# A planner for four interleaved streams gets new weights and a lean per kind of part

## The chip, the cores and the metric

The kernel runs on one core of one Trainium2 chip. The metric is the device time of one execution in microseconds (us), lower is better. The core has five engines that work side by side, each through its own queue of instructions in fixed order: PE (TensorE, matrix products), DVE (VectorE), ACT (ScalarE), POOL (GpSimd) and SP (SyncE, here only transfers). They wait for each other on semaphores.

## What is computed

Two decoder layers over x (4 batch entries, 512 tokens, 128 features) and a context of 77 tokens for each entry, all in float32. Every step adds its result to x:

```python
x = x + L0_attn(layernorm(x))        # shift mix, gated scan over time
x = x + L0_xattn(layernorm(x), ctx)  # a1: 16-head causal attention + MLP; a2: 16-head attention to ctx + MLP
x = x + L0_ffn(layernorm(x))         # hidden layer rounded to an 8-bit float
x = x + L1_attn(layernorm(x))        # "gla": gated linear attention, 16 heads of 8
x = x + L1_xattn(layernorm(x), ctx)  # "xa": 16-head attention to ctx
x = x + L1_ffn(layernorm(x))         # "moe": 8 experts, the top 2 gated
```

## The kernel before

**Lanes, passes, halves.** Two batch entries are in work at a time, as lane 0 and lane 1 (`b`); two passes (`it`) cover the four entries. What works on all 512 tokens of an entry is its stream `"m"`: the projections and the 16 steps of the causal attention (`a1`), and the gated linear attention (`gla`). What works on 256 tokens (norms, MLPs, attention to the context, experts) is stream 0 or 1, one for each half. So up to six streams are open at once, three for each lane.

**Parts.** `batch_parts` (from L66) writes an entry's work as a list of parts: stream, tag, engine, a weight in us, the parts that it follows, and the PSUM rooms that it opens. Tags used below: `a1_norm` to `a1_q`, `a1_k`, `a1_v` (norm and projections ahead of a1), and per step of a1 `s` (scores, PE, L770), `m` (row maximum, DVE, L1480), `x` (exponential, ACT, L1234), `i` (reciprocal, DVE, L1484), `g` (scaling, POOL, L1868), `t` (transposes, PE, L778), `e`/`d` (evacuation, ACT L1243, DVE L1496), `v` (values, PE, L791), `o` (DVE, L1505). The attentions to the context have like parts (`s` L927, `t` L934, `e` L1359, `v` L951). `prep`, `prep_c` and `prep_w` prepare weights once, in lane 0's first pass; lane 1's first a1 is held until `prep_w` is done. `ALONE` (near L347) lets one lane at a time be inside a1, and one inside `gla`. Norms are L1607 to L1631 on DVE, L1905 on POOL, L888 on PE, L1317 to L1321 on ACT; MLP and output products are L896 and L908; the experts' are L1060, L1066 and L1068.

**Planner.** `schedule` (near L390) runs while the program is built, not on the chip. Each (lane, stream, engine) has a list of parts in fixed order. The planner looks at the head of each list. A head is open if all parts that it follows are planned, and if a PSUM room is to be had. Its earliest time `start` is the latest of: its predecessors' ends plus a hop of 0.1 or 0.25 us, the room's end plus 0.1 us, and the time at which its engine comes free, plus 1.4 us where ACT has to change its function table. The head with the smallest `start` of all engines is taken, a tie goes to the lane that is behind, and its engine is busy for its weight. The resulting `ORDER` is the order in which `run` writes each engine's instructions, and `SLOTS` the PSUM banks. Weights come from `PLAN`, by kind of part and engine. The order inside one stream on one engine is always that of the list: only the interleaving of streams is chosen.

```python
if best is None or (start, behind) < best[0:2]:
    best = (start, behind, key, fit[1])
```

On the chip nothing of the weights is left. An engine's queue executes in the planned order and waits at each part for its semaphores, whatever stands behind it.

Of the kernel before, what the change touches and what calls it, by code (L numbers as in the profile page):

```python
# [63 lines left out]
    "ck_xa.pool": 1.35, "ctx_norm.act": 0.59, "ctx_norm.dve": 0.345, "ctx_norm.pe": 0.07,  # L64
    "ctx_stats.dve": 0.886, "ctx_stats.pool": 0.414, "ffn.dve": 1.35, "ffn.pe": 0.721, "ffn.pool": 0.756,
    "ffn_hid.act": 0.973, "ffn_hid.pe": 1.212, "ffn_norm.act": 0.232, "ffn_norm.dve": 0.217,  # L66
    "ffn_norm.pe": 0.423, "gla.c.dve": 0.998, "gla.g.pe": 4.21, "gla.q.pool": 1.431, "gla.s.pe": 1.803,
    "gla.u.dve": 1.014, "gla_exp.act": 1.492, "gla_in.act": 0.607, "gla_in.dve": 0.734, "gla_in.pe": 2.404,
    "gla_log.act": 2.112, "gla_log.dve": 0.681, "gla_norm.act": 0.233, "gla_norm.dve": 0.535,
    "gla_norm.pe": 0.328, "gla_out.dve": 0.536, "gla_out.pe": 0.424, "gla_out.pool": 0.866,  # L70
    "gla_ready.dve": 1.991, "gla_rms.act": 1.071, "gla_rms.dve": 2.081, "gla_rms.pe": 0.608,
    "gla_soft.act": 1.011, "gla_sq.act": 0.864, "gla_sq.dve": 0.738, "gla_sq.pe": 2.06, "gla_sum.act": 1.294,
    "in_norm.act": 0.863, "in_norm.dve": 0.443, "in_norm.pe": 0.385, "in_stats.dve": 1.496,
# [1940 lines left out]
```

## Time and profile before

| | us |
|---|---|
| median of 3 runs | 1008.6 |
| lowest and highest of them | 1006.43, 1010.68 |
| the profiled execution's own time | 1008.97 |
| span of its instructions | 1007.2 |

The rest of the table is one execution's profile: PE 86% busy, DVE 72%, ACT 59%, POOL 44%, transfers only in the first tenth. A line number is the kernel's line at which an instruction is issued. "Idle before" is the time for which an engine did nothing ahead of an instruction, and the name behind it what it waited for. The granted clock is that of PE: 1.00 is 2.4 GHz, 0.50 is 1.2 GHz, and a value between is a mixture of the two over the stretch.

### The profile page before, as it was taken

The numbers are of one execution on the slowest core, as the hardware profiler recorded it, in microseconds if no ns is written. First come the engines' busy times: TensorE is split into PE (matmuls) and PEld (weight loads), VectorE is DVE, ScalarE is ACT, GpSimd is POOL, SyncE is SP. The second block draws the span as 40 slices with busy tenths as digits, with TensorE's granted clock in tenths as the row PEclk, the third lists the DMA queues.
The fourth block names the chain that finished last, engine by engine and source line by source line (L and its number), as shares of the span: only waits on it lengthen the run. The fifth ranks groups of instructions, "written<-read, shape, count | busy, mean of one in ns | idle before, by whom it ended". The sixth has DMA issues, their size and how long they took to land.

```text
span 1007.2 us, 17173 instructions
## 1 busy us (share of the span) xinstructions
PE 864.3 (86%) x6266; PEld 576.3 (57%) x6266; DVE 728.7 (72%) x1704; ACT 593.2 (59%) x1218; POOL 440.1 (44%) x457
## 2 busy tenths in 40 slices
PE   1759997989899879888998989899898998879997
PEld 0524555556767733467774445565675784346785
DVE  3756887688786568887647788787778656879752
ACT  1434894878465654365634478689655565446662
POOL 4332566466344215634223355665635321473420
PEclk9968998989999999899977899899899999989996
DMA  6510000000000000000000000000000000000000
GB/s 98 133 31 0 2 2 1 1 1 2 2 1 2 1 1 0 1 1 1 7 1 16 1 1 2 1 1 2 1 1 1 2 2 1 0 0 1 2 1 21
DMA packets 33645, 8.69 MB, mean 9 GB/s; under 512 B 23555, under 2 KB 33179, under 8 KB 33563
## 3 DMA queue, kind: packets, MB, share of 16 engines
q1 hardware_dynamic: 27840, 7.23, 3.4%
q10 hardware_dynamic: 5723, 0.37, 0.4%
q8 instruction: 51, 0.84, 0.4%
q14 instruction: 31, 0.25, 0.1%
HBM read 6.55 MB, written 1.05 MB: 8 GB/s over the span
## 4 chain that ended last, share of the span: by engine, by line
PE 46%; DVE 32%; ACT 9%; issue 7%; POOL 5%; DMA 1%; SPq 1%; DVEq 0%; POOLq 0%; ACTq 0%
PE psum L896 5%; PE psum L770 5%; PE psum L908 5%; PE psum L778 5%; DVE scratch L1623 4%; DVE nmax L1480 4%; PE psum L927 4%; PE psum L934 3%; ACT room_p L1234 3%; DVE stat L1607 3%; PE psum L755 3%; DVE wide_k L1577 2%; PE psum L1068 2%; DVE scratch L1653 2%; DVE sm L1648 2%
## 5 line engine op out<-in xcount | busy, mean ns | idle before, releaser
L1868 POOL TENSOR_TENSOR room_p<-room_p,rrec 128x1024 f32<-128x1024 f32 (+3 forms) x128 | 159.1, 1254 | 130.8 <-DVE rrec L1484 130.0
L1234 ACT ACTIVATE room_p<-psum,nmax 128x512 f32<-128x512 f32 x256 | 173.0, 700 | 31.7 <-DVE nmax L1480 31.3
L1480 DVE TENSOR_REDUCE nmax<-psum 128x2 f32<-128x1024 f32 x128 | 154.1, 1211 | 17.9 <-PE psum L770 17.7
L1905 POOL TENSOR_TENSOR rstd<-var_eps,minus_half 128x2 f32<-128x2 f32 x96 | 67.4, 702 | 224.0 <-DVE var_eps L1618 212.5
L770 PE MATMUL psum<-wide_k,wide_q 32*128 32x512 f32 x512 | 111.3, 670 | 25.3 <-ACT room_p L1234 15.4
L1923 POOL TENSOR_TENSOR scratch<-scratch,sm 128x616 f32<-128x616 f32 x64 | 77.3, 1215 | 95.9 <-DVE sm L1659 95.9
L778 PEld LDWEIGHTS psum<-ident,room_p 128*128 128x128 f32 x640 | 74.8, 149 | 51.2 <-POOL room_p L1868 24.6
L1359 ACT ACTIVATE wide_v<-psum 77x1024 f32<-77x1024 f32 x64 | 64.7, 1017 | 55.6 <-PE psum L934 55.4
L778 PE MATMUL psum<-ident,room_p 128*128 128x128 f32 x640 | 91.2, 292 | 6.5 <-POOL room_p L1868 4.8
L927 PE MATMUL psum<-wide_k,wide_q 128*128 128x308 f32 x256 | 79.1, 440 | 4.5 <-issue 2.4
L934 PE MATMUL psum<-ident,scratch 128*77 128x128 f32 x512 | 69.3, 280 | 4.0 <-DVE scratch L1653 3.4
L770 PEld LDWEIGHTS psum<-wide_k,wide_q 32*128 32x128 f32 x512 | 36.0, 190 | 63.0 <-ACT room_p L1234 32.2
L888 PE MATMUL psum<-ident,scratch 128*128 128x128 f32 x160 | 35.6, 320 | 38.2 <-DVE scratch L1623 38.1
L934 PEld LDWEIGHTS psum<-ident,scratch 128*77 128x77 f32 x512 | 59.3, 151 | 15.8 <-issue 7.6
L1363 ACT ACTIVATE scratch<-scratch 128x616 f32<-128x616 f32 x64 | 45.7, 714 | 34.4 <-DVE scratch L1653 33.8
L1648 DVE TENSOR_REDUCE sm<-psum 128x8 f32<-128x616 f32 x64 | 49.8, 779 | 19.6 <-PE psum L927 19.5
L1892 POOL TENSOR_TENSOR wide_v<-wide_k,wide_q 128x512 f32<-128x512 f32 x32 | 42.3, 1344 | 46.4 <-DVE wide_k L1577 46.2
L927 PEld LDWEIGHTS psum<-wide_k,wide_q 128*128 128x128 f32 x256 | 45.0, 190 | 23.3 <-issue 9.9
L1234 ACT ACTIVATION_READ_ACCUMULATOR room_p<-psum,nmax 128x1 f32 x256 | 56.2, 220 | 0.0
L888 PEld LDWEIGHTS psum<-ident,scratch 128*128 128x128 f32 x160 | 19.4, 155 | 59.8 <-DVE scratch L1623 48.6
L1653 DVE TENSOR_TENSOR scratch<-psum,sm 128x616 f32<-128x616 f32 x64 | 51.2, 800 | 2.2
L1657 DVE TENSOR_REDUCE sm<-scratch 128x8 f32<-128x616 f32 x64 | 49.8, 778 | 0.8 <-ACT scratch L1363 0.8
(262 smaller groups left out, 1785.4 us busy)
## 6 DMA issues: line engine op xcount, KB each, us to landing
x_in<-in_x_dram SPq DMA_DIRECT2D x8, 128.0 KB, 2.2
li_a<-in_L_xattn_a_li_w_dram SPq DMA_DIRECT2D x4, 256.0 KB, 4.4
out_dram<-x SPq DMA_DIRECT2D x8, 128.0 KB, 1.9
wq_a<-in_L_xattn_a_wq_dram SPq DMA_DIRECT2D x2, 256.0 KB, 4.3
wo_a<-in_L_xattn_a_li_w_dram SPq DMA_DIRECT2D x2, 256.0 KB, 4.0
wide_o<-in_L_ffn_w_dram SPq DMA_DIRECT2D x2, 256.0 KB, 4.2
moe_w<-in_L_ffn_w_dram SPq DMA_DIRECT2D x2, 256.0 KB
wk_a<-in_L_xattn_a_wk_dram SPq DMA_DIRECT2D x1, 256.0 KB, 5.9
```

The costliest lines, as they stand in the source:

```text
L770: mk = mm(ps[:, k, :], wide_q[b][r, m, tok(i)], wide_k[b][r, m, :], start=True, stop=True)
L778: m = pe.transpose(ps[:, tok(g)], p_ring[:, n % P_RING, g, tok(j)], ident[:, :])
L927: m = mm(ps[:, k, 0:HG * CK], wide_q[b][:, f, tok(i)], xk_wide[b][:, f].rearrange("p h t -> p (h t)"), start=True, stop=True)
L934: m = pe.transpose(ps[0:CK, k // 4, (k % 4) * P:(k % 4 + 1) * P], xp(b, h, n)[:, k, :], ident[:, :])
L1234: ins = A(p_ring[:, n % P_RING, g, :], ps[:, k, :], ACT.Exp, bias=nmax[b][:, n % 2, g:g + 1], accum_out=rsum[b][:, n % 2, g:g + 1])
L1359: A(xpT(b, h), ps[0:CK].rearrange("p n (h s) -> p (n h) s", h=4), ACT.Copy).then_inc(*free)
L1480: V.tensor_reduce(nmax[b][:, n % 2, 2 * p:2 * p + 2], ps, AX_X, ALU.max, negate=True).then_inc(*by("row_max", n, p))
L1648: V.tensor_reduce(top, s4, AX_X, ALU.max).then_inc(*step())
L1653: V.tensor_tensor(xp(b, h, n).rearrange("p (n h) t -> p n h t", n=2), s4, last(top, CK), ALU.subtract).then_inc(*free)
L1868: G.tensor_tensor(part_p, part_p, last(rrec[b][:, n % 2, 2 * p:2 * p + 2], T - (n % NT) * P), ALU.mult).then_inc(*by("p_scaled", n, p))
L1905: return G.tensor_tensor(dst, src, minus_half[0:src.shape[0], :].to_broadcast([src.shape[0], n]), ALU.pow).then_inc(*by(*tell))
L1923: G.tensor_tensor(xp(b, h, n), xp(b, h, n), last(sm[b][:, 2 * h + n % 2, 2, :], CK), ALU.mult).then_inc(*by("xprobs", t, h, n))
```

## The change

All weights in `PLAN` are new, with two digits after the point; the two keys of `prep_mix` and `prep_mixed`, which no part has, are gone. A new dictionary `LEAN` holds a number from -1 to 1 for each kind of part and engine. The planner adds it to the earliest time when it compares heads; the time at which the part is then booked stays the earliest time. A head with a negative lean is preferred, one with a positive lean is put back. `TABLES` says that `prep` and `prep_mix` need the exponential's table. The parts, their instructions, shapes and buffers stay; their interleaving in each queue and the PSUM banks follow from the plan.

```diff
 PLAN = {
-    "a1.d.dve": 0.683, "a1.e.act": 0.508, "a1.g.0.pool": 1.761, "a1.g.1.pool": 1.856, "a1.g.2.pool": 1.3,
+    "a1.d.dve": 0.67, "a1.e.act": 0.59, "a1.g.0.pool": 1.93, "a1.g.1.pool": 1.31, "a1.g.2.pool": 0.72,
...
-    "in_stats.pool": 0.796, "keys_a2.pool": 2.875, "keys_xa.pool": 2.584, "ln1_norm.dve": 2.163,
+    "in_stats.pool": 0.44, "keys_a2.pool": 3.98, "keys_xa.pool": 4, "ln1_norm.dve": 4.14,
...
+LEAN = {
+    "a1.d.dve": 0.42, "a1.e.act": 0.75, "a1.g.0.pool": -0.84, "a1.g.1.pool": -0.2, "a1.g.2.pool": -1,
+    "a1.g.3.pool": 0.11, "a1.i.dve": 0.08, "a1.m.dve": 0.13, "a1.o.dve": 0.48, "a1.s.pe": 0.1,
+    "a1.t.pe": -0.92, "a1.v.0.pe": 0.94, "a1.v.1.pe": -0.32, "a1.v.2.pe": -0.64, "a1.v.3.pe": 0.44,
+    "a1.x.act": -0.73, "a1_h_norm.act": -1, "a1_h_norm.dve": -0.13, "a1_h_norm.pe": 0.38, "a1_hid.act": 0.34,
...
+    "a1_mlp.pool": 0.77, "a1_norm.act": -0.48, "a1_norm.dve": 0.15, "a1_norm.pe": -1, "a1_out.dve": 0.46,
...
+    "in_norm.act": -0.31, "in_norm.dve": 0.2, "in_norm.pe": 0.01, "in_stats.dve": -1, "in_stats.pool": -0.26,
+    "keys_a2.pool": 0.66, "keys_xa.pool": -0.58, "ln1_norm.dve": 0.39, "ln1_norm.pool": -0.82,
...
+}
...
-TABLES = {"x": EXP, "mix_kv": EXP, "moe_top": EXP, "gla_soft": EXP, "gla_exp": EXP, "gla_log": LN, "gla_rms": ("ln", "exp"),
+TABLES = {"x": EXP, "mix_kv": EXP, "moe_top": EXP, "prep": EXP, "prep_mix": EXP, "gla_soft": EXP, "gla_exp": EXP, "gla_log": LN, "gla_rms": ("ln", "exp"),
...
-            if best is None or (start, behind) < best[0:2]:
-                best = (start, behind, key, fit[1])
+            turn = start + LEAN.get(plan_name(tag, e), 0.0)
+            if best is None or (turn, behind) < best[0:2]:
+                best = (turn, behind, key, fit[1], start)
...
-        start, _, key, names = best
+        _, _, key, names, start = best
```

## Rows read from the trace of the kernel before

**Rows 1.** The page: busy time, share of the span and instructions of each engine.

```profile
PE 864.3 (86%) x6266; PEld 576.3 (57%) x6266; DVE 728.7 (72%) x1704; ACT 593.2 (59%) x1218; POOL 440.1 (44%) x457
```

**Rows 2.** The page: the chain that ended last, by engine.

```profile
PE 46%; DVE 32%; ACT 9%; issue 7%; POOL 5%; DMA 1%; SPq 1%; DVEq 0%; POOLq 0%; ACTq 0%
```

**Rows 3.** Busy time by stretch: columns in the first line, then ten stages.

```profile
core 0: us, PE busy (x) PEld busy (x) DVE busy (x) ACT busy (x) POOL busy (x), PEclk, DMA share, GB/s
0.00:87.16 87.16, 46.79 (x167) 25.40 (x167) 47.57 (x160) 24.86 (x53) 30.76 (x63) 0.88 0.40 76
87.16:163.05 75.89, 66.76 (x651) 41.59 (x650) 61.92 (x113) 56.57 (x154) 44.73 (x43) 0.93 0.01 1
163.05:354.82 191.77, 171.69 (x1469) 124.76 (x1469) 141.89 (x343) 129.85 (x274) 90.69 (x91) 0.95 0.01 1
354.82:411.70 56.88, 47.24 (x114) 19.21 (x115) 45.79 (x55) 25.99 (x34) 23.75 (x19) 0.97 0.00 0
411.70:495.00 83.30, 74.27 (x602) 56.81 (x601) 64.39 (x161) 47.59 (x79) 33.62 (x33) 0.96 0.01 3
495.00:580.16 85.16, 78.47 (x317) 49.62 (x314) 54.70 (x186) 38.35 (x77) 26.56 (x35) 0.80 0.02 6
580.16:643.87 63.71, 55.41 (x601) 33.00 (x601) 52.35 (x93) 52.99 (x144) 39.93 (x32) 1.00 0.01 2
643.87:836.28 192.41, 174.45 (x1502) 128.30 (x1499) 144.19 (x348) 128.86 (x271) 91.16 (x92) 0.95 0.01 1
836.28:893.20 56.92, 47.29 (x114) 19.08 (x115) 45.95 (x56) 25.99 (x33) 23.67 (x19) 0.97 0.00 1
893.20:1007.20 114.00, 101.93 (x747) 78.56 (x745) 69.92 (x194) 62.16 (x101) 35.23 (x34) 0.89 0.02 6
```

**Rows 4.** Busy time by stretch: the last attention to the context and most experts.

```profile
893.20:985.00 91.80, 85.14 (x689) 65.98 (x687) 65.61 (x184) 58.46 (x93) 35.23 (x34) 0.96 0.01 3
```

**Rows 5.** Waits of PE, whole span: us in total, times, longest us.

```profile
PE psum L888 <- DVE scratch L1623: 38.1, 26, 7.3
...
PE psum L770 <- ACT room_p L1234: 15.4, 17, 3.1
PE psum L951 <- ACT wide_v L1359: 9.7, 16, 1.1
```

**Rows 6.** Waits of PE from 0 to 87.2 us.

```profile
PE psum L888 <- DVE scratch L1623: 22.4, 8, 7.3
```

**Rows 7.** Instructions of PE in order of time, the projections of both lanes: start, us.

```profile
65.28 8.21 PE L755 MATMUL psum<-scratch,wq_a 128*128 128x512 f32 x16
73.33 7.03 PE L755 MATMUL psum<-scratch,wk_a 128*128 128x512 f32 x16
80.20 7.03 PE L761 MATMUL psum<-wv_a,scratch 128*128 128x512 f32 x16
87.16 2.52 PE L770 MATMUL psum<-wide_k,wide_q 32*128 32x512 f32 x16
```

**Rows 8.** Instructions of DVE in order of time, between the lanes' first attentions.

```profile
155.97 0.27 DVE L1524 TENSOR_TENSOR wide_o<-wide_o 8x128 f32<-8x128 f32 x1
...
157.39 4.39 DVE L1538 TENSOR_SCALAR wide_o<-wide_o,c_st 8x128 f32<-8x128 f32 x1
161.71 0.41 DVE L1638 TENSOR_TENSOR scratch<-psum,y_plus 128x256 f32<-128x256 f32 x1
...
166.21 2.35 DVE L1480 TENSOR_REDUCE nmax<-psum 128x2 f32<-128x1024 f32 x2
```

**Rows 9.** POOL in the same stretch.

```profile
159.46 2.24 POOL L1858 TENSOR_TENSOR wide_k<-xk_a,head_rows 128x1232 f32<-128x1232 f32 x1
```

**Rows 10.** Instructions of PE in order of time: two like groups of the experts.

```profile
496.57 1.16 PE L1068 MATMUL psum<-moe_w,wide_q 128*128 128x128 f32 x8
...
510.24 2.08 PE L1068 MATMUL psum<-moe_w,wide_q 128*128 128x128 f32 x8
```

**Rows 11.** Groups of ACT by line: table loads, the largest of eleven such groups.

```profile
L1330 ACT ACT_TABLE_LOAD x17 | 21.8, 1283 | 0.3
```

More of the change, by code:

```diff
@@ L49 @@
 PLAN = {
[14 rows of a table removed]
[L64 to L73, printed above, removed]
-    "in_stats.pool": 0.796, "keys_a2.pool": 2.875, "keys_xa.pool": 2.584, "ln1_norm.dve": 2.163,
@@ L75 @@
-    "ln1_norm.pool": 0.734, "ln2_norm.dve": 2.834, "ln2_norm.pool": 0.75, "mix_kv.act": 0.738,
-    "mix_kv.pe": 2.201, "mix_norm.act": 0.467, "mix_norm.dve": 0.989, "mix_norm.pe": 0.795,
-    "mix_scan.dve": 1.686, "mixed.dve": 1.456, "mixed.pe": 0.824, "mixed.pool": 1.067, "moe_gates.dve": 0.493,
-    "moe_gates_fm.act": 0.269, "moe_gates_fm.pe": 0.311, "moe_hid.act": 0.3, "moe_hid.pe": 0.947,
-    "moe_mix.dve": 0.45, "moe_mix.pe": 0.968, "moe_norm.act": 0.115, "moe_norm.dve": 0.898,
-    "moe_norm.pe": 0.342, "moe_out.dve": 0.401, "moe_out.pe": 5.311, "moe_rnorm.pool": 0.554,
@@ L81 @@
-    "moe_route.pe": 0.468, "moe_top.act": 0.214, "moe_top.dve": 0.994, "prep.act": 0.159, "prep.dve": 0.946,
-    "prep.pool": 1.862, "prep_c.dve": 0.196, "prep_mix.act": 0.498, "prep_mix.dve": 2.021,
-    "prep_mix.pe": 1.163, "prep_mixed.dve": 0.653, "prep_w.act": 1.341, "prep_w.pe": 0.838,
-    "shift.dve": 1.707, "shift.pe": 0.941, "shift.pool": 0.297, "ungated.pool": 0.275, "xa.e.act": 0.928,
-    "xa.m.dve": 1.524, "xa.o.act": 0.593, "xa.p.pool": 0.765, "xa.r.dve": 1.01, "xa.s.pe": 1.14,
@@ L86 @@
-    "xa.t.pe": 0.677, "xa.v.pe": 0.631, "xa.x.act": 0.624, "xa_norm.act": 0.219, "xa_norm.dve": 0.695,
-    "xa_norm.pe": 0.197, "xa_out.dve": 0.972, "xa_out.pe": 1.689, "xa_out.pool": 0.92, "xa_q.act": 0.936,
-    "xa_q.pe": 0.907, "y_a1.pool": 0.533, "y_a2.pool": 0.858, "y_b1.pool": 0.508, "y_b2.pool": 1.343,
-    "y_xa.pool": 1.279,
[13 rows of a table added]
+    "ck_xa.pe": 3.26, "ck_xa.pool": 1.37, "ctx_norm.act": 0.28, "ctx_norm.dve": 0.15, "ctx_norm.pe": 0.02,
+    "ctx_stats.dve": 0.36, "ctx_stats.pool": 0.56, "ffn.dve": 2.67, "ffn.pe": 0.82, "ffn.pool": 0.36,
@@ new lines @@
+    "ffn_hid.act": 1.06, "ffn_hid.pe": 1.18, "ffn_norm.act": 0.14, "ffn_norm.dve": 0.76, "ffn_norm.pe": 0.26,
+    "gla.c.dve": 0.39, "gla.g.pe": 4.14, "gla.q.pool": 1.93, "gla.s.pe": 0.6, "gla.u.dve": 0.52,
+    "gla_exp.act": 1.09, "gla_in.act": 0.23, "gla_in.dve": 0.45, "gla_in.pe": 2.49, "gla_log.act": 4.26,
+    "gla_log.dve": 0.97, "gla_norm.act": 0.29, "gla_norm.dve": 0.77, "gla_norm.pe": 0.37, "gla_out.dve": 2.46,
+    "gla_out.pe": 0.6, "gla_out.pool": 0.31, "gla_ready.dve": 2.18, "gla_rms.act": 0.46, "gla_rms.dve": 1.91,
@@ new lines @@
+    "gla_rms.pe": 0.92, "gla_soft.act": 1.4, "gla_sq.act": 0.34, "gla_sq.dve": 1.9, "gla_sq.pe": 1.87,
+    "gla_sum.act": 1.27, "in_norm.act": 1.44, "in_norm.dve": 0.83, "in_norm.pe": 0.16, "in_stats.dve": 1.81,
+    "in_stats.pool": 0.44, "keys_a2.pool": 3.98, "keys_xa.pool": 4, "ln1_norm.dve": 4.14,
+    "ln1_norm.pool": 0.89, "ln2_norm.dve": 3.94, "ln2_norm.pool": 0.72, "mix_kv.act": 1.44, "mix_kv.pe": 1.63,
+    "mix_norm.act": 0.71, "mix_norm.dve": 1.19, "mix_norm.pe": 0.49, "mix_scan.dve": 0.38, "mixed.dve": 1.55,
@@ new lines @@
+    "mixed.pe": 0.56, "mixed.pool": 1.2, "moe_gates.dve": 0.92, "moe_gates_fm.act": 0.1,
+    "moe_gates_fm.pe": 0.09, "moe_hid.act": 0.94, "moe_hid.pe": 0.49, "moe_mix.dve": 0.87, "moe_mix.pe": 1.26,
+    "moe_norm.act": 0.25, "moe_norm.dve": 1, "moe_norm.pe": 0.22, "moe_out.dve": 0.53, "moe_out.pe": 2.57,
+    "moe_rnorm.pool": 0.72, "moe_route.pe": 0.53, "moe_top.act": 0.21, "moe_top.dve": 1.01, "prep.act": 0.2,
+    "prep.dve": 0.41, "prep.pool": 1.23, "prep_c.dve": 0.14, "prep_w.act": 1.01, "prep_w.pe": 1.81,
@@ new lines @@
+    "shift.dve": 2.09, "shift.pe": 1.07, "shift.pool": 0.88, "ungated.pool": 0.39, "xa.e.act": 1.24,
+    "xa.m.dve": 1.69, "xa.o.act": 0.68, "xa.p.pool": 1.62, "xa.r.dve": 0.52, "xa.s.pe": 1.03, "xa.t.pe": 0.76,
+    "xa.v.pe": 0.74, "xa.x.act": 0.51, "xa_norm.act": 0.5, "xa_norm.dve": 1.02, "xa_norm.pe": 0.38,
+    "xa_out.dve": 1.05, "xa_out.pe": 1.64, "xa_out.pool": 1.07, "xa_q.act": 1.09, "xa_q.pe": 0.9,
+    "y_a1.pool": 0.46, "y_a2.pool": 1.07, "y_b1.pool": 1.32, "y_b2.pool": 1.86, "y_xa.pool": 1.16,
+}
```

22 lines of the change are left out of this document (added), and 33 rows, old and new, of tables (LEAN, PLAN).

## The prediction

> **What bounds the kernel now.** I read the page's shares first. PE is busy for 864.3 of 1007.2 us, the next engine, DVE, for 728.7 [rows 1]. PE has 142.9 us without work; that is all that an interleaving can win while each matrix product keeps its duration. The chain that ended last says that PE is not the bound everywhere: 46% of it lies on PE, 32% on DVE [rows 2]. So the second view is the busy time by stage, cut where PE begins another kind of work [rows 3]. For each row the reader should take PE's busy time from the length. From 0 to 87.16 us it leaves 40.4 us, the time to the first a1 score. From 87.16 to 163.05 (lane 0 alone in a1) 9.1. From 163.05 to 354.82 (lane 1 in a1, then both in the attention to the context and its MLP) 20.1. In gla 9.6. In the stage behind it 9.0, in the hand-over from pass 0 to pass 1 6.7. Pass 1: a1 alone 8.3, the mixed stage 18.0, gla 9.6, the rest 12.1. The sum is the 142.9.
>
> Last I read what PE waits for. The largest entry is the norm's transposes that wait for DVE, 38.1 us [rows 5], and 22.4 us of it lie ahead of the first a1 score [rows 6]. The next are short: scores behind exponentials, 15.4 us in 17 waits, and values behind evacuations, 9.7 us in 16 [rows 5].
>
> **What the change can and cannot move.** The instructions are the same, so 864.3 us of PE work stay, but for the clock. Inside a stream the order on each engine is fixed; only where two streams have open parts on one engine can a weight or a lean do anything. In the stages with one lane alone in a1 (75.9 and 63.7 us) and in gla (56.9 and 56.9 us) [rows 3] little else is open. The trace supports this for gla: in both passes it takes the same to 0.04 us. I put these four stages at zero. The cover is the fixed order of the list; if another lane's halves are mixed in, the cost is their own work moved, which is missing elsewhere.
>
> **The mixed stages.** Here leans decide. In a1 of the second lane the transposes get -0.92, the exponentials -0.73, three of four scalings -0.2 to -1, while the MLP's hidden part on ACT gets 0.34 and the output's sum on DVE 0.46. The second lane's a1 is therefore put ahead of the first lane's halves, where the plan before took whichever was earliest by a fraction of a us. What a better interleaving is worth I bound by rows of this trace. PE is busy for 171.69 of 191.77 us, 89.5%, in the mixed stage of pass 0, for 174.45 of 192.41, 90.7%, in pass 1, for 74.27 of 83.30, 89.2%, behind gla, and for 78.47 of 85.16, 92.1%, in the hand-over [rows 3]. The best share of such a stage is 85.14 of 91.80, 92.7%, in the second pass's attention and experts [rows 4]. Were all at 92.7%, they would last 185.2, 188.2, 80.1 and 84.6 us: 6.6, 4.2, 3.2 and 0.5 less, 14.5 in all. The other end is not zero, as a worse interleaving is as easy to plan as a better one; by the same width it is 14.5 more. I take half of the gain, -7.2 us: the best share is one that this program reaches somewhere with the same engines, and the planner is given 180 more numbers to choose from, but it works on estimated times, not on these.
>
> **The front.** DVE works through scans, sums and norms of four halves, one behind the other, and PE waits 22.4 us for them in eight pieces [rows 6]. From 65.28 us come 48 projections for both lanes in 22.0 us, and only then the first score at 87.16 [rows 7]. Lane 0's a1 needs its own two halves and 24 of the projections. Done first, the other 24 (11.0 us) would lie beside its attention, where PE has 9.1 us free [rows 3]. So the gain lies between nothing and about 11.0 us. Against it: weights and leans carry no lane, so nothing in the diff prefers lane 0 as such, though `in_stats.dve` at -1 and `ln1_norm.dve` at 4.14 instead of 2.163 shift which half runs through first. I take half, -5.5 us.
>
> **The hand-over between the lanes in pass 0.** Lane 1's first row maximum runs at 166.21, behind DVE's work for lane 0's halves from 161.71 on [rows 8], while its scores come from 163.05 on [rows 3]. With the maximum at 0.13 and the output's sum at 0.46 it may go first. Its scores need some 0.7 us, which leaves at most 2.4 us, and the halves' norms come that much later. I take zero, since the halves' work is what fills PE next; both ends are 2.4 us.
>
> In the same place DVE takes 4.39 us for an 8x128 operation, where a like one took 0.27, while POOL ran a 2.24 us spread of the keys from 159.46 on [rows 8, 9]. The spread (`keys_a2`) now has lean 0.66 and weight 3.98 and could move behind other POOL work, which would end that operation up to 2.2 us earlier. PE's output products cover all but half a us of it, so I add nothing. The Trainium skill (GPSIMD Engine Reference, Key points) says that POOL shares its SBUF interfaces with DVE and contends with some of DVE's modes. The trace agrees here, with 4.39 against 0.27 us; by that rule each reordering also changes which pairs collide, which is another unknown of either sign.
>
> **Tables.** ACT loads a function table 50 times in eleven groups (17 of them in the largest), 1.283 us each [rows 11]. The interleaving decides how often exponentials and GELUs alternate. Four loads more or less are 5.1 us on ACT, which is busy for 593 of 1007 us; I count zero and keep 5.1 us on both sides where nothing covers them. The entry for `prep` in `TABLES` changes nothing that I can see: this part comes while the exponential's table is in.
>
> **The sum.** -7.2 and -5.5 are -12.7. The profiled execution took 1008.97 us, so 996.3; it stands 0.4 above the median of 1008.6, which gives 995.9, and I say 996.
>
> **Rivals.** *No difference, about 1008.* The trace holds a trial of this: the mixed stage runs in both passes over the same work, with the lanes swapped and another interleaving, and takes 191.77 and 192.41 us, 0.3% apart, although PE's busy time in it differs by 2.8 us [rows 3]. If stages of this length end where DVE, ACT and PE together end, another order gives the same. Against it, both orders come from one set of weights. If only one of my two terms comes and the other is returned, this case is there: -5.5 or -7.2, plus some.
>
> *Slower, about 1019.* The place is the mixed stages; the mechanism is a queue that holds a ready part behind one whose input is not there. The weights are further from durations than before: `keys_a2` is planned at 3.98 us and took 2.24 [rows 9]. The plan then believes a part ready that on the chip is not. The two short waits of PE, 25.1 us in 33 pieces [rows 5], are what such misses cost, 0.76 us each. With 13 more than are removed it is 10 us: 1008.6 + 10 = 1019. It decides from 7 more on, which is 0.5%. Against it: DVE, ACT and POOL have slack of 28, 41 and 56%.
>
> *Much faster, about 981.* Place: the hand-over from pass 0 to pass 1. PE has clock 0.80 there over 85.16 us [rows 3], so 40% of it, 34 us, are at 1.2 GHz. A group of eight expert products takes 1.16 us before it and 2.08 in it [rows 10]. Mixed with denser work at 2.4 GHz these 34 us would take 1.16/2.08 of it, 19 us, 15 less: 996 - 15 = 981. What speaks against it is that the experts of four halves come together with the norms of the next pass whatever the leans. The Trainium skill (TensorE: Matmul & The Clock Gate, Terms) puts the loss at the throttled time times the withheld share, 17 us for these 34, so 979; the rows give 15 since not all of a product's time scales.
>
> *The change does nothing.* New weights of this size cannot leave all queues as they are; this has no chance of its own.
>
> **How the numbers follow.** About 0.5%, 5 us, is what a measurement of this kernel can tell from no change. Forecast (988 to 1003): 0.50. Much faster: 0.14. No difference (1003.6 to 1013.6): 0.18. Slower: 0.18. Faster by over 0.5% is 0.64, within it 0.18, slower 0.18. The likeliest case's own range is 988 to 1003, from the sum with one or two of the unknown terms at an end. The range that should hold the time 8 times in 10 reaches from 981, the much faster case's middle, to 1016, which takes in the lower part of the slower case and leaves about a tenth out on each side.
>
> **What would show it.** Front: the first score well before 87.16 us, and PE's wait for the norms of DVE under 22.4 us. Mixed stages: PE's share up from 89.5 and 90.7% towards 92.7%, lengths under 191.8 and 192.4 us. Fixed stages: gla at 56.9 us again, a1 alone at 64 to 69. Slower case: more and longer waits of scores and values for ACT than 15.4 and 9.7 us. Clock: more than 0.80 in the hand-over. I would be wrong if a lane's a1 alone or gla changed much in length, or if PE's busy time moved by more than 5 us, since then the clock and not the waiting had decided.

## The result, and the profile after

The changed kernel takes **966.06 us** (median of 4 runs, 956.65 to 971.41), the kernel before beside it 1009.55 (4 runs, 1006.43 to 1010.68). The ratio is 0.954, with a 95% interval of 0.946 to 0.963. In a later comparison the same kernel took 964.74 us over 6 runs. It is faster, as forecast, but by 44 us where 13 were forecast, and the time lies 15 us below the range. Medians and ranges here take in every run, while the ratios with their intervals and the readings at one clock leave out the slow ones, those over 1.5% above the fastest of their kernel.

Line numbers grow by 36: L770 is now L806, L888 is L924, L951 is L987. The page of the profiled execution (956.65 us, the fastest of the runs), to be held against [rows 1, 2]:

```profile
span 954.9 us, 17164 instructions
...
PE 858.3 (90%) x6266; PEld 568.5 (60%) x6266; DVE 714.5 (75%) x1704; ACT 588.6 (62%) x1216; POOL 439.8 (46%) x457
...
PE 59%; DVE 21%; ACT 10%; issue 5%; POOL 3%; ACTq 1%; DVEq 0%; POOLq 0%
```

PE's busy time went from 864.3 to 858.3 us, and PE without work from 142.9 to 96.6. The chain lies on PE for 59% instead of 46%, on DVE for 21 instead of 32. ACT has two table loads fewer. So of 52.3 us of span 46.3 were waiting of PE and 6.0 its work. The stages, cut where [rows 3] are cut, at the kinds of PE's work:

```profile
core 0: us, PE busy (x) PEld busy (x) DVE busy (x) ACT busy (x) POOL busy (x), PEclk, DMA share, GB/s
0.00:73.88 73.88, 47.85 (x143) 27.16 (x143) 42.98 (x158) 20.23 (x47) 30.89 (x63) 0.84 0.47 89
73.88:156.80 82.92, 73.67 (x659) 41.64 (x658) 62.82 (x109) 62.02 (x163) 44.75 (x43) 0.98 0.00 1
156.80:328.40 171.60, 163.62 (x1463) 118.09 (x1461) 135.28 (x332) 126.17 (x265) 89.68 (x90) 1.00 0.01 1
328.40:387.40 59.00, 48.93 (x138) 21.23 (x137) 48.94 (x70) 28.16 (x39) 24.51 (x21) 1.00 0.00 0
387.40:497.40 110.00, 104.61 (x773) 81.84 (x772) 81.01 (x238) 62.10 (x109) 43.03 (x45) 0.92 0.02 5
497.40:535.20 37.80, 32.99 (x117) 18.51 (x116) 30.46 (x103) 16.06 (x33) 15.73 (x21) 0.79 0.02 4
535.20:612.40 77.20, 70.64 (x649) 40.06 (x648) 58.34 (x100) 60.63 (x159) 42.07 (x33) 1.00 0.01 1
612.40:783.90 171.50, 163.55 (x1461) 118.04 (x1461) 135.28 (x332) 126.19 (x265) 89.64 (x90) 1.00 0.01 1
783.90:842.90 59.00, 48.92 (x138) 21.23 (x138) 48.94 (x70) 28.16 (x39) 24.50 (x21) 1.00 0.00 1
842.90:952.10 109.20, 103.48 (x747) 80.71 (x745) 70.05 (x193) 58.86 (x99) 35.01 (x34) 0.88 0.02 5
```

Around the hand-over between the passes the prediction had cut before at 495 and at 580.16. Its last expert product ends at 529.9 and its first score of pass 1 is at 568.4, so the kernel before is read here once more, with the cuts that answer to those of after:

```profile
411.70:529.90 118.20, 107.20 (x777) 83.21 (x776) 82.07 (x239) 63.54 (x113) 42.55 (x45) 0.91 0.01 2
529.90:568.40 38.50, 33.90 (x108) 18.43 (x108) 30.90 (x103) 15.64 (x30) 15.72 (x21) 0.75 0.04 11
568.40:643.87 75.47, 67.06 (x633) 37.79 (x633) 58.47 (x99) 59.75 (x157) 41.82 (x33) 1.00 0.01 1
893.20:1003.40 110.20, 101.93 (x747) 78.56 (x745) 69.49 (x193) 62.16 (x101) 35.23 (x34) 0.90 0.01 2
```

| stage | before | after | difference | PE without work |
|---|---|---|---|---|
| to the first score | 87.2 | 73.9 | -13.3 | 40.4 to 26.0 |
| lane 0 in a1 | 75.9 | 82.9 | +7.0 | 9.1 to 9.3 |
| mixed, pass 0 | 191.8 | 171.6 | **-20.1** | 20.1 to 8.0 |
| gla | 56.9 | 59.0 | +2.1 | 9.6 to 10.1 |
| behind gla, to the last expert product | 118.2 | 110.0 | -8.2 | 11.0 to 5.4 |
| hand-over | 38.5 | 37.8 | -0.7 | 4.6 to 4.8 |
| first lane in a1, pass 1 | 75.5 | 77.2 | +1.7 | 8.4 to 6.6 |
| mixed, pass 1 | 192.4 | 171.5 | **-20.9** | 18.0 to 8.0 |
| gla | 56.9 | 59.0 | +2.1 | 9.6 to 10.1 |
| behind gla | 110.2 | 109.2 | -1.0 | 8.3 to 5.7 |
| tail | 3.8 | 2.8 | -1.0 | 3.8 to 2.8 |

Four fifths of the gain lie in the two mixed stages. PE works there for 95% of the time, against 89.5 and 90.7, at clock 1.00 against 0.95. Of the 20.1 us of the first, 12.1 are idle time and 8.1 busy time; of the latter 1.7 reappear in gla (48.93 against 47.24). Waits of PE, first over the whole span, against [rows 5]; then from 0 to 73.9 us, against [rows 6]:

```profile
PE psum L924 <- DVE scratch L1659: 16.9, 17, 4.9
PE psum L806 <- ACT room_p L1270: 9.6, 20, 1.2
...
PE psum L987 <- ACT wide_v L1395: 0.4, 2, 0.2
```

```profile
PE psum L924 <- DVE scratch L1659: 6.9, 5, 4.9
```

The norms' transposes wait 16.9 us instead of 38.1, scores 9.6 instead of 15.4, and the values of the attentions to the context 0.4 instead of 9.7. In the front it is 6.9 instead of 22.4. Where that came from is seen in PE's instructions in order of time (start, us), against [rows 7]:

```profile
60.23 6.41 PE L791 MATMUL psum<-scratch,wq_a 128*128 128x512 f32 x8 [0.19 <-ACT scratch L1357]
66.48 3.60 PE L791 MATMUL psum<-scratch,wk_a 128*128 128x512 f32 x8
69.92 3.60 PE L797 MATMUL psum<-wv_a,scratch 128*128 128x512 f32 x8
73.35 0.60 PE L924 MATMUL psum<-ident,scratch 128*128 128x128 f32 x4
73.88 1.14 PE L806 MATMUL psum<-wide_k,wide_q 32*128 32x512 f32 x8
...
80.70 0.67 PE L791 MATMUL psum<-scratch,wq_a 128*128 128x512 f32 x1 [0.42 <-ACT room_p L1270]
```

Before, 48 projections for both lanes stood ahead of the first score; now lane 0's 24 do, and lane 1's lie inside lane 0's a1. The other shift is in the mixed stage. Lane 0's first scores against the context, before and after:

```profile
246.21 1.04 PE L927 MATMUL psum<-wide_k,wide_q 128*128 128x308 f32 x3
```

```profile
197.21 1.02 PE L963 MATMUL psum<-wide_k,wide_q 128*128 128x308 f32 x3
```

They ran behind all 32 score parts of lane 1's a1 (two for each of its 16 steps) and run now behind 16 of them. In the planned order, 17 parts of lane 0's halves stood on PE inside lane 1's a1 before, 24 now; and 5 parts of halves inside gla before, 10 now (PE's instructions in that row went from 114 to 138). The halves of one lane are advanced during the other lane's a1. At the start of that stage a third shift shows: before, PE ran out of work behind lane 1's first scores and waited 3.1 us for an exponential (until 169.0 us); now lane 0's output products stand between the first scores, and up to 180 us no wait for an exponential is longer than 0.4 us.

### The profile page after: what moved, and what is told of

Its sections match the earlier page's. It is cut to its first block, busy times and chain, and to the rows that moved or that the text cites. A ratio compares the mean times of both kernels' runs of the same rounds, so it can differ in the third digit from the quotient of the medians.

```text
span 954.9 us, 17164 instructions
## 1 busy us (share of the span) xinstructions
PE 858.3 (90%) x6266; PEld 568.5 (60%) x6266; DVE 714.5 (75%) x1704; ACT 588.6 (62%) x1216; POOL 439.8 (46%) x457
## 4 chain that ended last, share of the span: by engine, by line
PE 59%; DVE 21%; ACT 10%; issue 5%; POOL 3%; ACTq 1%; DVEq 0%; POOLq 0%
PE psum L806 8%; PE psum L932 7%; PE psum L944 7%; PE psum L814 5%; ACT room_p L1270 5%; PE psum L963 4%; PE psum L970 4%; DVE nmax L1516 3%; PE psum L791 3%; PE psum L827 3%; PE psum L1104 3%; DVE sm L1684 3%; DVE scratch L1689 3%; PE psum L987 2%; PE psum L1096 2%
## 5 line engine op out<-in xcount | busy, mean ns | idle before, releaser
L1516 DVE TENSOR_REDUCE nmax<-psum 128x2 f32<-128x1024 f32 x128 | 154.0, 1209 | 16.2 <-PE psum L806 15.7
L806 PE MATMUL psum<-wide_k,wide_q 32*128 32x512 f32 x512 | 115.5, 637 | 18.0 <-ACT room_p L1270 9.6
L814 PEld LDWEIGHTS psum<-ident,room_p 128*128 128x128 f32 x640 | 69.1, 140 | 47.8 <-issue 29.7
L814 PE MATMUL psum<-ident,room_p 128*128 128x128 f32 x640 | 86.5, 279 | 1.6 <-ACT wide_q L1366 0.9
L806 PEld LDWEIGHTS psum<-wide_k,wide_q 32*128 32x128 f32 x512 | 36.4, 183 | 56.6 <-ACT room_p L1270 29.2
L970 PEld LDWEIGHTS psum<-ident,scratch 128*77 128x77 f32 x512 | 57.4, 148 | 17.1 <-issue 9.9
L1399 ACT ACTIVATE scratch<-scratch 128x616 f32<-128x616 f32 x64 | 45.5, 714 | 30.3 <-DVE scratch L1689 29.7
L1684 DVE TENSOR_REDUCE sm<-psum 128x8 f32<-128x616 f32 x64 | 50.4, 788 | 17.9 <-PE psum L963 17.8
L963 PEld LDWEIGHTS psum<-wide_k,wide_q 128*128 128x128 f32 x256 | 45.1, 190 | 17.8 <-issue 5.1
L924 PE MATMUL psum<-ident,scratch 128*128 128x128 f32 x160 | 34.6, 311 | 17.4 <-DVE scratch L1659 16.9
L924 PEld LDWEIGHTS psum<-ident,scratch 128*128 128x128 f32 x160 | 19.4, 152 | 42.1 <-DVE scratch L1659 24.8
```

Source lines behind the costliest of these rows:

```text
L806: mk = mm(ps[:, k, :], wide_q[b][r, m, tok(i)], wide_k[b][r, m, :], start=True, stop=True)
L814: m = pe.transpose(ps[:, tok(g)], p_ring[:, n % P_RING, g, tok(j)], ident[:, :])
L963: m = mm(ps[:, k, 0:HG * CK], wide_q[b][:, f, tok(i)], xk_wide[b][:, f].rearrange("p h t -> p (h t)"), start=True, stop=True)
L970: m = pe.transpose(ps[0:CK, k // 4, (k % 4) * P:(k % 4 + 1) * P], xp(b, h, n)[:, k, :], ident[:, :])
L1516: V.tensor_reduce(nmax[b][:, n % 2, 2 * p:2 * p + 2], ps, AX_X, ALU.max, negate=True).then_inc(*by("row_max", n, p))
L1684: V.tensor_reduce(top, s4, AX_X, ALU.max).then_inc(*step())
```

## The experiments

**Theories.** *Order by stage:* each stage's interleaving gains what its row shows, and the gain comes with it when that piece alone is taken. *Clock:* the gain is mostly that the granted clock is higher, 0.953 against 0.928 in the two profiles, and the order moves little by itself. *Weights:* the new weights alone carry it, and the leans are trimming. Later one more: *surroundings:* a stage's order gains only beside the orders that it was found with.

Most experiments splice the two planned orders. Both plans are computed in the kernel, the list of one is taken up to a named part, then that of the other, without what has been taken; PSUM banks are assigned by going through the merged list as the planner does. Only the order differs. `GATE` is the start of lane 1's a1 in pass 0, `GLA` that of lane 0's first product for gla in pass 0. In the diffs the line replaced is

```diff
-ORDER, SLOTS, TIMES = schedule(LANE_OFFSET)
+OF_AFTER, OF_BEFORE = plan_of(NEW_PLAN, NEW_LEAN), plan_of(OLD_PLAN, {})
+GATE, GLA = (1, 0, ("a1", "gate"), "pe"), (0, 0, ("gla_in", 0), "pe")
```

with one line more, which stands at each. Kernels under one head ran beside the same runs of the kernel before, whose median was 1011.58, 1009.13 and 1010.54 us in the three comparisons.

### Which stretch carries the gain

**front_only:** after's order up to the start of lane 1's a1 in pass 0, before's from there.

```diff
+ORDER, SLOTS, TIMES = replay(merged((OF_AFTER, GATE), (OF_BEFORE, None)))
```

> The planned orders of the two kernels are spliced: everything planned up to lane 1's a1 gate of pass 0 comes from the changed kernel (lane 0's projections and first scores ahead of lane 1's projections), everything behind it keeps the order of before. Theory A (stages add up; the front is worth 6 us, each mixed stage 20): lane 1's first score 6 us earlier than 163, the mixed stage still about 190 us, median 1002 to 1004. Theory B (the shorter mixed stage follows from the staggered front): mixed stage of pass 0 near 172 us, median 985 or less.

Measured: 1012.65 us (10 runs, 998.41 to 1017.83), ratio 0.999 (0.994 to 1.005). The profiled execution took 1017.83 at clock 0.916:

```profile
0.00:72.20 72.20, 46.59 (x142) 26.64 (x142) 43.86 (x158) 20.25 (x47) 30.93 (x63) 0.86 0.48 91
72.20:158.50 86.30, 77.77 (x675) 45.05 (x674) 64.17 (x115) 62.03 (x163) 44.83 (x44) 0.96 0.01 1
...
407.40:535.10 127.70, 117.55 (x777) 91.23 (x777) 81.94 (x238) 63.74 (x113) 42.64 (x45) 0.82 0.01 2
```

Neither the 1002 to 1004 us of theory A came nor the 985 of theory B. In the stages the front's gain is there: the first score comes at 72.2 us, lane 1's at 158.5 instead of 163.1. In this execution, the longest of the ten, the stage behind gla, whose order is before's, takes 127.7 us at clock 0.82 instead of 118.2 at 0.91, and that eats it. One profile doesn't tell whether the splice or the execution did that; the reading at one clock, below, parts them.

**rest_only:** the reverse.

```diff
+ORDER, SLOTS, TIMES = replay(merged((OF_BEFORE, GATE), (OF_AFTER, None)))
```

> The reverse splice: the order of before up to lane 1's a1 gate of pass 0, the changed kernel's order behind it. Theory A: the gain is in the order behind the front, so this keeps all but 6 to 7 us of it: 963 to 976 us, with the mixed stage of pass 0 at 170 to 175 us. Theory B: without the staggered front the first mixed stage stays near 190 us: 985 or more.

Measured: 978.36 us (4 runs, 977.41 to 979.6), ratio 0.967 (0.960 to 0.974), 2 us above theory A's range and well under theory B's 985. Its mixed stages:

```profile
163.80:339.20 175.40, 166.88 (x1448) 120.58 (x1448) 133.58 (x327) 127.55 (x268) 89.75 (x90) 0.96 0.01 1
...
629.00:800.50 171.50, 163.53 (x1462) 118.05 (x1462) 135.34 (x332) 126.18 (x265) 89.76 (x90) 1.00 0.01 1
```

The first of them has nearly before's clock, 0.96, and takes 16.4 us less than before's 191.8; at clock 1.00 it is 171.5. So about 16 of the 20 us of a mixed stage are its order, and 4 go with the clock.

**mixed_only** and **mixed_undone:** the mixed stage of pass 0 alone put into before, and alone taken back out of after.

```diff
+ORDER, SLOTS, TIMES = replay(merged((OF_BEFORE, GATE), (OF_AFTER, GLA), (OF_BEFORE, None)))
...
+ORDER, SLOTS, TIMES = replay(merged((OF_AFTER, GATE), (OF_BEFORE, GLA), (OF_AFTER, None)))
```

> Only the mixed stage of pass 0 (from lane 1's a1 gate to lane 0's first gla projection) has the changed kernel's order; all else is as before. Theory A: that stage falls from 192 to about 172 us and the end comes 15 to 20 us earlier, 989 to 994 us. Theory C (the stage only hands lane 1's last MLP work on to the gla stage behind it, and gives the time back there): gla or what follows grows by 10 us or more, end within 5 us of 1009.

> The changed kernel with the order of before in the mixed stage of pass 0 alone. Theory A: 15 to 20 us of the gain are lost, 981 to 986 us against 966. Theory C: 966 to 970. The rival that the order matters little and the granted clock of a run decides: within the changed kernel's own spread, 957 to 971.

Measured: mixed_only 1015.73 us (10 runs), ratio 1.000 (0.994 to 1.005); mixed_undone 984.0 (4 runs, 980.05 to 993.51), 0.974 (0.965 to 0.983). The mixed stage and gla of each, mixed_only first:

```profile
171.80:346.40 174.60, 163.47 (x1447) 117.82 (x1447) 133.73 (x327) 127.06 (x268) 89.67 (x90) 0.98 0.01 1
346.40:416.40 70.00, 53.76 (x137) 22.79 (x136) 49.70 (x70) 28.54 (x39) 24.79 (x21) 0.90 0.00 0
```

```profile
153.40:341.70 188.30, 165.47 (x1468) 120.24 (x1467) 142.08 (x342) 128.69 (x271) 90.71 (x91) 0.98 0.01 1
341.70:398.70 57.00, 45.95 (x114) 18.52 (x115) 45.27 (x54) 26.00 (x33) 23.72 (x19) 1.00 0.00 0
```

In mixed_only the stage is short, but gla takes 70.0 us with 16.2 of PE's idle time, against 56.9 with 9.6: the cut falls where work of the halves has been moved from one side to the other. This execution took 1020.38 us, among the longest of the ten, and 8.5 us of that lie ahead of the first score (95.7 us instead of 87.2), so its stages are compared and not its total. In mixed_undone the mixed stage takes 188.3 us for after's 171.6, 16.7 more. So the order of this stage does have the effect that its row shows, and mixed_only hid it by its cut; mixed_undone's median is in the range of theory A, and mixed_only's stays within 5 us of the kernel beside it, as theory C said.

### The leans, the cut, and the halves of the mixed stage

**weights_alone:** the changed kernel without leans.

```diff
-LEAN = {
...
-}
+LEAN = {}
```

> The changed kernel with an empty table of leans: only the new weights act. They were chosen together with the leans, and this plan has lane 1's six projections ahead of lane 0's first score again, and 1 instead of 10 of the halves' parts in gla. Theory: weights and leans are one setting and neither carries the gain alone: 990 to 1015 us. Rival (the weights do it, the leans trim): 965 to 975.

Measured: 1079.21 us (4 runs, 1078.2 to 1079.46), ratio 1.070 (1.066 to 1.075). PE without work is 196.4 us, and the mixed stage of pass 0 takes 201.1. Waits of PE, whole span (line numbers are 2 below before's):

```profile
PE psum L886 <- DVE scratch L1621: 39.2, 21, 6.3
PE psum L858 <- POOL wide_v L1890: 20.8, 13, 4.4
...
PE psum L906 <- DVE scratch L1698: 12.1, 7, 6.5
```

The first of them is as in the kernel before (38.1 us). The second, for POOL's products of gla, was there

```profile
PE psum L860 <- POOL wide_v L1892: 7.7, 12, 1.0
```

and the last 2.5 us in 3 waits. Waits that were of 1.0 and 1.7 us at most are now of 4.4 and 6.5. It looks like the prediction's slower case, ready parts behind one whose input is far off, but no row here shows what stood ready behind. The theory that the weights carry the gain falls: without the leans they cost 7%, more than either expectation had. Nor is it enough to advance the halves: this plan has 23 of their parts on PE inside lane 1's a1, and 1 in gla.

**mixed_and_gla:** as mixed_only, but up to lane 1's last product of gla.

```diff
+ORDER, SLOTS, TIMES = replay(merged((OF_BEFORE, GATE), (OF_AFTER, (1, 0, ("gla", "g", G_PAIRS - 1), "pe")), (OF_BEFORE, None)))
```

> As mixed_only, but the changed kernel's order reaches on to the last gla product of lane 1, so that lane 1's last MLP parts stay mixed into lane 0's gla. In mixed_only the mixed stage fell by 17 us and the gla stage grew from 57 to 70 us. Theory C (one block: the mixed stage is shorter because work is handed to gla, and gla takes it only if its order mixes it in): from lane 1's first score to the last gla product 230 to 236 us instead of 249, and a median 12 to 18 us under before. Rival (the order behind must fit too): the gain is lost in the stage behind, median within 5 us of before.

Measured: 1001.93 us (10 runs, 993.4 to 1010.84), ratio 0.992 (0.988 to 0.996).

```profile
164.40:341.80 177.40, 166.91 (x1448) 120.14 (x1448) 133.77 (x327) 127.28 (x268) 89.73 (x90) 0.96 0.01 1
341.80:400.70 58.90, 48.88 (x138) 21.13 (x137) 48.93 (x70) 28.16 (x39) 24.41 (x21) 1.00 0.00 0
400.70:527.40 126.70, 115.04 (x778) 89.26 (x777) 81.93 (x239) 63.68 (x113) 42.70 (x45) 0.85 0.01 2
```

The median is 7 us under the one beside it, between theory C's 12 to 18 and the rival's 5. gla is at 58.9 us again, and mixed stage and gla together take 236.3 us instead of 248.6. In this execution 8.5 us are given back behind gla, by an order that is before's to the part. PE's idle time there is 11.7 us against 11.0; its busy time is 115.04 against 107.20, at clock 0.85 against 0.91, so 7.8 of the 8.5 us are the clock's. The Trainium skill (TensorE: Matmul & The Clock Gate, Terms) puts the loss at the throttled time times the withheld share. With the lengths and mean clocks of these rows that is an estimate of 19.0 us here (126.7 times 0.15) and 10.6 before (118.2 times 0.09), 8.4 apart. The trace agrees within what two digits of the clock allow, with the 7.8 us by which PE's busy time grew.

**mixed_first_half** and **mixed_second_half:** after's order only up to lane 1's last value of a1, and only from there to the end of gla.

```diff
+ORDER, SLOTS, TIMES = replay(merged((OF_BEFORE, GATE), (OF_AFTER, (1, 0, ("a1", "v", A1_STEPS - 1), "pe")), (OF_BEFORE, None)))
...
+ORDER, SLOTS, TIMES = replay(merged((OF_BEFORE, (1, 0, ("a1", "v", A1_STEPS - 1), "pe")), (OF_AFTER, (1, 0, ("gla", "g", G_PAIRS - 1), "pe")), (OF_BEFORE, None)))
```

> Only the part of the mixed stage up to lane 1's last a1 value has the changed kernel's order, in pass 0. There lane 0's halves come further during lane 1's a1 (24 of their parts on PE instead of 17, the first context scores behind half of a1's scores instead of all). Theory D (this lead makes the gain): the rest of the stage is shorter by 8 to 12 us though its order is that of before, median 1000. Rival (the order in the second half makes it): the stage stays at 189 to 192 us.

> The complement: the order of before up to lane 1's last a1 value of pass 0, then the changed kernel's up to the last gla product. Theory D: no more than 4 us gained to the last gla product, median 1005 to 1012. Rival: 8 to 15 us gained, median 995 to 1001.

Measured: 1015.97 us, ratio 1.005 (1.001 to 1.010), and 1013.29, ratio 1.004 (1.001 to 1.007), 10 runs each. From lane 1's first score to the end of gla they take 249.0 and 243.0 us, where before takes 248.6 and both together 236.3. The first half alone brings nothing, the second 5.6, both 12.3. PE's idle time in these rows says the same: 29.7 us before, 30.4 with the first half, 26.7 with the second, 20.5 with both. Theory D, by which the lead alone makes the gain, falls. Advancing lane 0's halves inside a1 pays only if what follows is ordered for it, and the other way round.

### The clock, the lanes, the rest of pass 0, and rounding

**changed_again:** the changed kernel itself, for the spread between its executions.

> The changed kernel once more, for more of its times with their granted clock. Theory E (the order takes out PE's idle time, the clock is each execution's own): its times fall on a line against the clock, about 0.75 us for 0.001 as in the kernel of before (1004.4 us at 0.938, 1013.5 at 0.925), and at equal clock 0.935 it is 34 to 37 us below before (969 against 1006). Rival (the order itself holds the clock up): its mean clock is higher by 0.015 or more than before's in all executions, and at equal clock it is under 30 us faster.

Measured: 964.74 us (6 runs, 962.07 to 973.53), ratio 0.956 (0.951 to 0.960). Its profiled execution took 962.23 us at clock 0.949:

```profile
151.90:323.50 171.60, 163.62 (x1462) 118.12 (x1462) 135.29 (x332) 126.18 (x265) 89.78 (x90) 1.00 0.01 1
...
382.40:497.40 115.00, 109.89 (x773) 85.39 (x772) 80.22 (x238) 62.09 (x109) 43.14 (x45) 0.87 0.02 5
613.80:786.90 173.10, 165.13 (x1462) 118.97 (x1462) 135.31 (x332) 126.30 (x265) 89.78 (x90) 0.99 0.01 1
```

The mixed stages repeat to 0.0 and 1.6 us. The stage behind gla is 5.0 us longer, at clock 0.87 instead of 0.92 and with the same idle time (5.1 against 5.4 us). So this stage's clock varies between executions of one order. The rival, a clock that the order itself holds up in all executions, doesn't fit: one of them had 0.934, while the kernel before reached 0.938. Theory E's 34 to 37 us at equal clock are borne out below (35.7).

**lanes_together:** after's order, with lane 1's projections put ahead of lane 0's first score again, in both passes.

```diff
     for b, it, _, tag, e in order:
+        if b == 0 and tag == ("a1", "gate"):
+            for k in ((("a1_q", 1), "act"), (("a1_k", 1), "dve"), (("a1_v", 0), "act"), (("a1_v", 1), "dve")):
+                emit((1, it) + k)
         emit((b, it, tag, e))
```

> The changed kernel with one thing undone in both passes: lane 1's six projections, with what they follow, stand ahead of lane 0's first score again; all else keeps its place. Theory: in pass 0 the first score moves back from 74 to about 87 us and lane 1's first score from 157 to 163 us; in pass 1 PE does the same work in another place, with no more than 2 us. So 5 to 8 us slower than the changed kernel: 971 to 976 against 966. Rival (the stagger carries the later stages): 15 us or more.

Measured: 981.25 us (4 runs, 977.34 to 983.44), ratio 0.970 (0.966 to 0.974); 16.5 us more than changed_again, where the theory had 5 to 8 and its rival 15 or more.

```profile
0.00:86.50 86.50, 59.50 (x166) 32.51 (x166) 46.44 (x160) 25.23 (x53) 30.94 (x63) 0.86 0.41 76
86.50:167.90 81.40, 66.57 (x639) 41.55 (x638) 60.59 (x106) 57.57 (x156) 44.79 (x43) 0.90 0.01 1
167.90:339.40 171.50, 163.62 (x1461) 118.12 (x1461) 135.30 (x332) 126.19 (x265) 89.72 (x90) 1.00 0.01 1
...
513.50:564.30 50.80, 44.20 (x137) 22.94 (x135) 33.77 (x105) 20.88 (x39) 15.72 (x21) 0.84 0.01 3
```

The first score is 12.6 us later, lane 1's 11.1, and the hand-over takes 50.8 us instead of 37.8, of which the way from the first score of pass 1 to gla gives 5.4 back (243.3 us instead of 248.7). That lane 0 goes first is thereby shown as the cause of the front's gain. The mixed stage is at 171.5 us all the same, so the rival's reason, that the stagger carries the later stages, is not it: what was missed is lane 1's first score (11.1 us later and not 6), pass 1 (7.6 us and not 2), and the clock: read at one clock, below, 10.3 us remain.

**pass0_behind_front:** before's front, after's order to the last expert product of pass 0, before's pass 1.

```diff
+ORDER, SLOTS, TIMES = replay(merged((OF_BEFORE, GATE), (OF_AFTER, (1, 0, ("moe_out", 1), "pe")), (OF_BEFORE, None)))
```

> The order of before up to lane 1's a1 gate of pass 0, the changed kernel's up to the last expert product of lane 1, and the order of before in pass 1. In the changed kernel PE's idle time fell by 12.1 us in the mixed stage and by 5.6 in the stage behind gla. Theory (idle time adds up if the stages are taken as they follow each other): 16 to 19 us less idle time on PE than before, median 988 to 994 at a clock of 0.93. Rival (what pass 1 finds no longer fits): 1000 or more.

Measured: 1006.27 us (10 runs, 999.97 to 1011.3), ratio 0.996 (0.993 to 0.999). The mixed stage takes 176.1 us, gla 59.0. In the stage behind it PE has 6.7 us without work, for 11.0 before, and it still takes 119.4 us, as the clock there is 0.83. Over the whole span PE has 135.5 us without work, 7.4 less than before, where the theory had 16 to 19: of the 13.9 that the two stages lose, 3.2 come back in the hand-over and 3 more in the other stages. The rival's 1000 or more was right.

**weights_rounded:** the weights rounded to one digit, the leans kept.

```diff
+PLAN = {k: round(v, 1) or 0.1 for k, v in PLAN.items()}
```

> The changed kernel with its weights rounded to one digit after the point, leans as they are. The plan differs from the first mixed stage on: 27 and 32 instead of 10 of the halves' parts on PE fall into gla. Theory (the gain is that of one found order, not of the weights' sizes; a near setting gives an unrelated plan): 985 to 1040 us. Rival (weights and leans carry knowledge of durations that survives rounding): 960 to 975.

Measured: 1083.68 us (4 runs, 1080.64 to 1085.16), ratio 1.071 (1.067 to 1.076). Both expectations were lower, the theory's by 44 us. In pass 0 the mixed stage takes 175.5 us, and gla breaks, with 23.2 us without work for PE:

```profile
330.30:423.40 93.10, 69.95 (x215) 37.44 (x216) 61.04 (x104) 37.01 (x55) 30.40 (x27) 0.85 0.00 0
```

One wait there is 8.7 us long (transposes behind `wide_k` of DVE). Changes of mostly no more than 0.05 us in the weights turn the order over.

### All orders at one clock

Executions of one and the same kernel differ in mean granted clock, and the time follows it in the main: before took 1004.36 us at 0.938, 1009.46 at 0.928 and 1013.43 at 0.925, though single runs lie up to 9 us off such a line; the changed kernel 956.65 at 0.953, 962.7 at 0.946 and 973.53 at 0.934. A straight line of time on clock through the runs of each kernel, read at 0.935:

| order | median clock | us at 0.935 | against before |
|---|---|---|---|
| before (52 runs) | 0.930 | 1006.8 | |
| changed (9) | 0.946 | 971.1 | -35.7 |
| front_only (6) | 0.924 | 999.5 | -7.3 |
| rest_only (4) | 0.934 | 977.9 | -28.9 |
| mixed_only (6) | 0.925 | 1003.3 | -3.5 |
| mixed_and_gla (9) | 0.933 | 997.5 | -9.3 |
| mixed_first_half (10) | 0.924 | 1009.5 | +2.7 |
| mixed_second_half (10) | 0.921 | 1002.6 | -4.2 |
| pass0_behind_front (10) | 0.920 | 994.9 | -11.9 |
| mixed_undone (4) | 0.945 | 989.0 | -17.8 |
| lanes_together (4) | 0.937 | 981.4 | -25.4 |

The lines fall by 0.5 to 0.9 us for each 0.001 of clock. pass0_behind_front had no run above 0.929, mixed_second_half none above 0.924 and the changed kernel none below 0.934, so a few of these numbers lean on the line beyond or near the end of their runs. The line of before alone reads 1006.3, 1007.3 and 1002.8 us in the three comparisons. So a number of the last column is good to some 2 us, and to 4 for the kernels of the third comparison (changed_again, lanes_together, pass0_behind_front).

Front and rest add up: -7.3 and -28.9 are -36.2, the whole is -35.7. The rest is some -12 in pass 0, which leaves some -17 for pass 1. So 32 to 36 us are the order's at the same clock. Of the 44 and 46 us between the medians the other 8 to 14 go with the clock, whose median is 0.946 instead of 0.930: 16 thousandths at 0.63 to 0.73 us (the lines of the two kernels) are 10 to 12. The theory *Clock*, by which that is most of the gain, falls. None of the other orders comes to the changed kernel's time.

**Surroundings** shows in three pairs. Taking the mixed stage of pass 0 back inside after costs 17.9 us at equal clock (989.0 less 971.1), putting it with gla into before brings 9.3. That 9.3 is not the sum of its halves, +2.7 and -4.2. And with before's order the stage leaves PE 22.8 us without work inside after, 20.1 inside before; with after's order 8.0 and 10.5.

Why an order has the clock that it mostly has, 0.920 to 0.945 for the splices, 0.930 before and 0.946 for the changed kernel, stays open. The old weights with leans, and rounded leans, weren't tried, nor was it tested by itself that pass 1 starts with lane 0 in the changed kernel and with lane 1 before.

## Why the prediction was right or wrong

**The step that failed: what a mixed stage can gain.** I bounded it by the best share of PE that a stage of before showed, 92.7% [rows 4], which gave 14.5 us for all of them, and took half. The two large stages came to 95.3 and 95.4%. What I should have read as headroom is PE's idle time in the same rows [rows 3], 20.1 and 18.0 us; the new order took 12 and 10 of it away. A share that one order reaches is no limit of the engines. Against -3.3 and -2.1 forecast stand -20.1 and -20.9; of the first some 16 are the order's (rest_only); the stage behind gla gave 8.2 for 1.6. The row of before that I took as evidence for a natural length, 191.77 and 192.41 us in both passes, was none: both came from one setting of the planner.

**The clock was put in one place only.** The price of 15 us stood in the rival on the hand-over between the passes. There little happened, 0.75 to 0.79 over 38 us. The clock rose to 1.00 in the mixed stages of the profiled execution, and the median rose by 0.016 overall, worth some 10 us. That PE lost its gaps there isn't shown as the cause: in pass 0 rest_only had 8.5 us of idle time and clock 0.96, mixed_undone 22.8 us and 0.98. My own mark for the clock, PE's busy time moved by more than 5 us, was met (6.0), but what I tied to it, that the clock and not the waiting had decided, was wrong: 46.3 of the 52.3 us of span were waiting. With the clock in the sum as its own term the range would have reached further down.

**The leans were read the wrong way round.** I read -0.92 on the transposes and -0.73 on the exponentials as a1 of the second lane put first. In the planned order lane 0's halves were advanced during lane 1's a1 instead, its context scores from 246.2 to 197.2 us. With weights that are new as well, the sign of a few leans didn't tell which stream wins. No number of the sum hung on this reading. The two keys that are gone from `PLAN`, `prep_mix` and `prep_mixed`, are four with their engines; nothing hung on that either.

**The front was right in mechanism and place.** Lane 0's projections alone go first; the bound of 11.0 us was for 24 projections at the price of [rows 7]. The first score came 13.3 us earlier and lane 1's 6.3, for which 5.5 was forecast; lanes_together and front_only show the cause. In pass 1 the same order brings nothing over before, which had two score parts there and then the 24 projections of the other lane: hand-over and first a1 take 115.0 us instead of 114.0. In reading what PE waits for, I called the next waits behind the 38.1 us short and passed over the second largest, 17.1 us in one piece ahead of PE's first product. It is the rest of the front's idle time and did not move, before and after:

```profile
PE psum L722 <- DVE wide_q L1451: 17.1, 1, 17.1
```

```profile
PE psum L758 <- DVE wide_q L1487: 17.2, 1, 17.2
```

**gla** was put at zero and moved by 2.1 us a pass, as it took in 24 more products of the halves. **A lane alone in a1** was expected at 64 to 69 us and took 82.9 and 77.2: the other lane's projections lie in it, so it was the wrong quantity to watch. I said that I would be wrong if these changed much; they did, and part of the front's gain was paid for there.

**Between the lanes' first attentions** nothing was forecast, with 2.4 us at either end for lane 1's first row maximum. It did go ahead of the halves' work: it starts 1.5 us behind the first scores (158.4 after 156.9) instead of 3.2, and PE's wait of 3.1 us behind them is 0.4. So that term was put at nothing and belonged near its better end. In the same place the 8x128 operation of DVE, 4.39 us [rows 8], is no longer covered by the output products:

```profile
146.60 3.49 DVE L1574 TENSOR_SCALAR wide_o<-wide_o,c_st 8x128 f32<-8x128 f32 x1
```

```profile
150.35 0.63 PE L853 MATMUL psum<-ident,wide_o 128*128 128x128 f32 x4 [2.71 <-DVE wide_o L1574]
```

PE waits 2.7 us for it, at the end of a stage that lasts 7.0 us longer for the 24 projections it took in. The operation is no faster for its 3.49 us. It started later in POOL's row of copies and spread, and it ends with them: POOL's spread ends at 150.01 us and the operation at 150.09; before, at 161.70 and 161.78. The cover of all but half a us, on which I had put it at nothing, is gone in the new order.

**Tables** count 48 instead of 50, 2.6 us on ACT, which is free for over a third of the time: no term, as said. The new entries in `TABLES` do nothing: without them the planner gives the changed kernel's order to the part.

**The rivals.** *No difference* rested on the argument of natural length and fell. *Slower* is real in weights_alone and weights_rounded, at +7%, and absent in the kernel as changed, whose leans and weights belong together. *Much faster*, 981 us, came nearest and is still 15 us short, and the place was the wrong one.

## What to carry to other kernels

Size the headroom of an interleaving by the idle time of the bounding engine in each stage, stage by stage, not by the best share that some stage has reached, and treat the clock as a term of its own. Compare two orders at the same granted clock, over several executions, as 10 us of 1000 can be the clock's alone. A piece of a planned order is tested with the stage that receives its moved work (at equal clock mixed_only showed 3.5 us, mixed_and_gla 9.3), and weights and leans from a search are one setting, not durations: don't drop or round some of them.
